# A first stage with filled chains, and eight late tiles scaled by GpSimd instead of VectorE

## The diff under test

The input comes in eight loads of four tiles instead of four loads, and the centroids and Wv are loaded from ScalarE's queue. Statistics are one running list: nine tiles of the next chunk stand between the dependent operations of the chunk at hand, and tiles of the second chunk are normalised between those of the third. The second norm's chain leaves the first stage and is done once, behind the first choosing. GpSimd normalises the last tile of every group of four and VectorE the other three; ScalarE normalises none (it did 3, 3, then 2, 2, 2, then 1, 1, 1 of four). ScalarE's expansion of `lane_neg` is cut into four parts. In the last stage GpSimd scales tiles 24 to 31, each behind one of its first eight scatters.

```diff
-    X_FIRST = 4
+    FILLED = 9
+    LANE_PARTS = 4
+    XG = 4
-    XN_ACT = (3, 2, 1)
+    XN_POOL = 1
@@ sync
-            load_x(0, X_FIRST).then_inc(x_first_in, 16)
-            for c in range(NCH):
-                load_x(X_FIRST if c == 0 else CHUNK[c], CHUNK[c + 1]).then_inc(x_in[c], 16)
-            sp.dma_start(cent_wv[:, 0:E], cent_dram).then_inc(cent_wv_in, 16)
-            sp.dma_start(cent_wv[:, E:E + D], wv_dram).then_inc(cent_wv_in, 16)
+            for i in range(NT // XG):
+                load_x(i * XG, (i + 1) * XG).then_inc(x_in[i], 16)
@@ gpsimd, behind its constants
+            def normalise(gr):
+                pool.wait_ge(rstd_ready, chunk_of(gr * TG) + 1)
+                for t in range((gr + 1) * TG - XN_POOL, (gr + 1) * TG):
+                    last = g.tensor_scalar(xn[:, t, 0:D], x[:, t, :], mean[:, t:t + 1], rstd[:, t:t + 1], ALU.subtract, ALU.mult)
+                last.then_inc(xn_by_pool, 1)
+            for gr in range(NG):
+                normalise(gr)
...
+            def scale_late(t):
+                pool.wait_ge(gather_in[t % AHEAD], 16 * (t // AHEAD + 1))
+                pool.wait_ge(turn_done, t - EARLY + 1)
+                g.tensor_scalar(scaled[:, t % EARLY, :], rows[:, t, 0:D], rows[:, t, AT_C:AT_C + 1], None, ALU.mult).then_inc(scaled_late, 1)
@@ gpsimd, the loop of scatters
                 if EARLY + SCALE_LAG + t < NT:
                     gather(EARLY + SCALE_LAG + t)
+                if EARLY + t < NT:
+                    scale_late(EARLY + t)
@@ scalar
-                a.activation(std[:, :, part], var_e[:, :, part], ACT.Sqrt).then_inc(std_ready, 1)
+                a.activation(std[:, part], var[:, part], ACT.Sqrt, bias=eps_ln[:, 0:1]).then_inc(std_ready, 1)
+            def sqrt_of_second():
+                act.wait_ge(var_2_ready, 1)
+                a.activation(std_2[:, :], var_2[:, :], ACT.Sqrt).then_inc(std_2_ready, 1)
...
+            act.dma_start(cent_wv[:, 0:E], cent_dram).then_inc(cent_wv_in, 16)
+            act.dma_start(cent_wv[:, E:E + D], wv_dram).then_inc(cent_wv_in, 16)
             a.activation(warm[:, :], lane_row[:, 0:1], ACT.Sqrt)
-            expand_lanes()
+            expand_lanes(0)
             sqrt_of(0)
-            normalise(0)
-            normalise(1)
+            expand_lanes(1)
+            expand_lanes(2)
             copy_xnT(0)
             copy_xnT(1)
             sqrt_of(1)
             copy_v(0)
             copy_v(1)
-            normalise(2)
-            normalise(3)
+            expand_lanes(3)
             for gr in range(2, NG + LAG):
                 if gr < NG:
                     copy_xnT(gr)
-                if gr == 3:
+                if gr == 2:
                     sqrt_of(2)
+                    sqrt_of_second()
                     a.activation(warm[:, :], mean[:, 0:1], ACT.Exp, scale=0.0)
-                if gr + 2 < NG:
-                    normalise(gr + 2)
                 for j in range(TG // TB):
                     copy_v((gr - LAG) * TG // TB + j)
@@ vector: rsqrts now of the first norm alone, with fillings
+                next(filling, None)
+                next(filling, None)
+                dve.wait_ge(var_ready, c + 1)
+                v_.tensor_scalar(var_half[:, part], var[:, part], -0.5, -0.5 * EPS_LN, ALU.mult, ALU.add)
+                next(filling, None)
                 dve.wait_ge(std_ready, c + 1)
+                step(v_.reciprocal(rough[:, part], std[:, part]), filling)
+                step(v_.tensor_tensor(nw_a[:, 0:n], rough[:, part], rough[:, part], ALU.mult), filling)
+                step(v_.tensor_tensor(nw_b[:, 0:n], nw_a[:, 0:n], var_half[:, part], ALU.mult), filling)
+                v_.scalar_tensor_tensor(rstd[:, part], nw_b[:, 0:n], 1.5, rough[:, part], ALU.add, ALU.mult).then_inc(rstd_ready, 1)
+                next(filling, None)
...
-            finish(statistics(0))
-            moments(0, nothing)
-            rsqrts(0, nothing)
-            finish(normalise(0))
-            finish(statistics(1))
-            filling = statistics(2)
-            moments(1, filling)
-            rsqrts(1, filling)
-            finish(normalise(1))
-            finish(filling)
-            moments(2, nothing)
-            rsqrts(2, nothing)
+            seen = statistics()
+            some(seen, CHUNK[1])
+            moments(0, seen)
+            rsqrts(0, seen)
+            finish(normalise(0))
+            some(seen, CHUNK[2] - CHUNK[1] - FILLED)
+            moments(1, seen)
+            rsqrts(1, seen)
+            rows_1 = normalise(1)
+            some(rows_1, TG - XN_POOL)
+            finish(seen)
+            moments(2, rows_1)
+            next(rows_1)
+            dve.wait_ge(var_ready, NCH)
+            v_.tensor_scalar(var_2[:, :], var[:, :], 1.0 + EPS_LN, EPS_LN * EPS_LN, ALU.mult, ALU.add).then_inc(var_2_ready, 1)
+            rsqrts(2, rows_1)
+            finish(rows_1)
             finish(normalise(2))
...
-            for c in range(len(CHOOSE) - 2):
+            choose(0)
+            second_norm()
+            for c in range(1, len(CHOOSE) - 2):
                 choose(c)
-            second_norm()
@@ vector, the last stage
-            def scale(t):
+            def add_base(t):
                 dve.wait_ge(gather_in[t % AHEAD], 16 * (t // AHEAD + 1))
-                dve.wait_ge(turn_done, t - EARLY + 1)
-                v_.tensor_scalar(scaled[:, t % EARLY, :], rows[:, t, 0:D], rows[:, t, AT_C:AT_C + 1], None, ALU.mult).then_inc(scaled_late, 1)
+                dve.wait_ge(scaled_late, t - EARLY + 1)
                 v_.tensor_tensor(rows[:, t, 0:D], rows[:, t, 0:D], rows[:, t, ZW:ZB], ALU.add).then_inc(late_ready, 1)
...
-                    scale(s + LOOK + 2)
                     add_base(s + LOOK + 2)
```

More of the change, by code:

```diff
@@ L110, in linear_attention_and_routed_experts @@
         stats = sb("stats", [P, NT, 6])
[L111 to L118, removed]
+        ms_a, ms_b = sb("ms_a", [P, 3, TC]), sb("ms_b", [P, TC])
+        mean, var, var_half = (sb(n, [P, NT]) for n in ("mean", "var", "var_half"))
+        std, rough = sb("std", [P, NT]), sb("rough", [P, NT])
+        nw_a, nw_b = sb("nw_a", [P, TC]), sb("nw_b", [P, TC])
+        rstd = sb("rstd", [P, NT])
+        var_2, var_2_half, std_2, rough_2, sq_2, nw_2, rstd_2 = (
+            sb(n, [P, NT]) for n in ("var_2", "var_2_half", "std_2", "rough_2", "sq_2", "nw_2", "rstd_2"))
         spread = sb("spread", [P, NT])
+        eps_ln = sb("eps_ln", [P, 1])
         warm = sb("warm", [P, 1])
@@ L159, in linear_attention_and_routed_experts @@
         y_own = sb("y_own", [P, 2, D])
-        x_first_in = sem("x_first_in")
-        x_in = [sem(f"x_in{c}") for c in range(NCH)]
+        x_in = [sem(f"x_in{i}") for i in range(NT // XG)]
         cent_wv_in, small_in, bias_in, attw_in, w2_in = (sem(n) for n in ("cent_wv_in", "small_in", "bias_in", "attw_in", "w2_in"))
@@ L174, in linear_attention_and_routed_experts @@
         stat_done, chain, var_ready, std_ready = sem("stat_done"), sem("chain"), sem("var_ready"), sem("std_ready")
-        xn_by_dve, xn_by_act, rstd_ready = sem("xn_by_dve"), sem("xn_by_act"), sem("rstd_ready")
+        xn_by_dve, xn_by_pool, rstd_ready, eps_ready = sem("xn_by_dve"), sem("xn_by_pool"), sem("rstd_ready"), sem("eps_ready")
+        var_2_ready, std_2_ready = sem("var_2_ready"), sem("std_2_ready")
         xt_done, xnT_ready = sem("xt_done"), sem("xnT_ready")
@@ L274, in _ @@
             sp.wait_ge(meta_ready, 2)
-            sp.wait_ge(xn_by_act, NG)
+            sp.wait_ge(xn_by_pool, NG)
             sp.wait_ge(xn_by_dve, NG)
@@ L320, in _ @@
             g.memset(ident[:, :], 0.0).then_inc(const_step, 1)
+            g.memset(eps_ln[:, :], EPS_LN).then_inc(eps_ready, 1)
             g.memset(head_mask[:, :], 1.0).then_inc(const_step, 1)
@@ L417, in copy_xnT, with expand_lanes @@
                 a.activation(xnT[:, gr * TG * P:(gr + 1) * TG * P], bank[gr % 2][:, :], ACT.Copy).then_inc(xnT_ready, 1)
[L419 to L428, removed]
+            def expand_lanes(q):
+                some = slice(q * P // LANE_PARTS, (q + 1) * P // LANE_PARTS)
+                a.activation(lane_neg[:, some, :], lane_row[:, some].unsqueeze(2).to_broadcast([P, P // LANE_PARTS, NT]), ACT.Copy)\
+                 .then_inc(lane_full, 1)
             def copy_v(b):
@@ L434, in copy_v @@
                              bank[2 + b % V_BANKS][:, 0:TB * (E + D)].rearrange("p (j d) -> p j d", j=TB), ACT.Copy).then_inc(v_copied, 1)
+            act.dma_start(cent_wv[:, 0:E], cent_dram).then_inc(cent_wv_in, 16)
+            act.dma_start(cent_wv[:, E:E + D], wv_dram).then_inc(cent_wv_in, 16)
             act.wait_ge(rows_ready, 1)
             a.activation(warm[:, :], lane_row[:, 0:1], ACT.Sqrt)
-            expand_lanes()
+            expand_lanes(0)
+            act.wait_ge(eps_ready, 1)
             sqrt_of(0)
-            normalise(0)
-            normalise(1)
+            expand_lanes(1)
+            expand_lanes(2)
```

(68 more changed lines are left out.)

## The program it belongs to

```python
xn = layernorm(x)                                  # eps 1e-5
# linear attention, 16 heads of 8 features
q, k, v = elu(xn @ Wq.T) + 1, elu(xn @ Wk.T) + 1, xn @ Wv.T
kv, k_sum = einsum('bnhd,bnhm->bhdm', k, v), k.sum(axis=1)
att = (einsum('bnhd,bhdm->bnhm', q, kv) / (einsum('bnhd,bhd->bnh', q, k_sum) + 1e-6)) @ Wo.T
# routed experts: each token goes to one of 8
aff = xn @ centroids.T
e = argmax(aff);  alpha = sigmoid(aff[e])
h = relu((layernorm(xn) * ln_g[e] + ln_b[e]) @ w1[e].T + b1[e])
y = xn + h @ w2[e].T + b2[e]
out = x + att + alpha * y + (1 - alpha) * xn
```

## Baseline

| | before |
|---|---|
| time, median of 3 runs | 166.6 us (166.12 to 166.93) |
| the profiled execution's own time | 166.79 us |
| its span | 165.1 us |
| granted TensorE clock, mean | 0.982 of full speed |
| busy: TensorE, VectorE, ScalarE, GpSimd | 139.7, 111.0, 105.7, 113.3 us |
| chain that ended last: TensorE, VectorE, issue, DMA, ScalarE, GpSimd | 66%, 16%, 6%, 4%, 4%, 1% |

### One profiled run, no edit

One profiled execution on the slowest core, in us unless ns is written; L12 is line 12 of the kernel. 1 busy time (PEld: TensorE's weight loads), 2 busy tenths in 40 slices (PEclk: granted clock), 3 DMA queues, 4 the chain that ended last, 5 costly groups with the idle time before them and its releaser, 6 DMA issues.

```text
span 165.1 us, 4618 instructions
## 1 busy us (share of the span) xinstructions
PE 139.7 (85%) x1106; PEld 131.3 (80%) x1106; DVE 111.0 (67%) x395; ACT 105.7 (64%) x332; POOL 113.3 (69%) x132
## 2 busy tenths in 40 slices
PE   0055969799998999999999999798999999999550
PEld 0044969698975888899999999697899999989540
DVE  3899484899986889899357563554467756665031
ACT  8477799799455657665667666546667666565220
POOL 7600000399958879988988768888888888787642
PEclk9999999999999999999999999999999999999975
DMA  4999100199946997777658888778788887543100
GB/s 138 285 297 427 69 0 0 47 340 310 274 93 151 287 322 212 203 172 203 167 134 251 262 280 189 184 194 187 159 176 169 175 166 169 96 36 52 64 16 32
DMA packets 26921, 28.83 MB, mean 175 GB/s; under 512 B 2960, under 2 KB 20880, under 8 KB 26768
## 3 DMA queue, kind: packets, MB, share of 16 engines
q1 hardware_dynamic: 22032, 23.76, 47.0%
q0 software_dynamic: 4864, 4.79, 18.6%
HBM read 17.92 MB, written 10.62 MB: 173 GB/s over the span
## 4 chain that ended last, share of the span: by engine, by line
PE 66%; DVE 16%; issue 6%; DMA 4%; ACT 4%; DVEq 1%; POOL 1%; SPq 1%; ACTq 0%
PE bank L638 21%; PE bank L650 21%; PE bank L603 5%; DMA x<-in_x 4%; PE bank L620 4%; PE bank L593 3%; PE bank L611 3%; PE bank L539 3%; DVE stats L700 2%; PE bank L630 2%; DVE lane_neg L837 2%; PE bank L530 2%; ACT hT L492 2%; DVE kv_all L885 2%; ACT L454 1%
## 5 line engine op out<-in xcount | busy, mean ns | idle before, releaser
L492 ACT ACTIVATE hT<-bank,b 128x128 f32<-128x128 f32 x156 | 44.6, 369 | 28.6 <-PE bank L638 23.1
L650 PE MATMUL bank<-w,hT 128*128 x312 | 43.5, 283 | 5.9 <-ACT hT L492 5.5
L650 PEld LDWEIGHTS bank<-w,hT 128*128 128x128 f32 x312 | 38.5, 194 | 7.6 <-issue 7.4
L370 POOL DMA_INDIRECT out<-rows,token_at x24 | 38.1, 1588 | 8.2 <-issue 6.4
L638 PE MATMUL bank<-zT,feat_k 128*128 128x128 f32 x312 | 41.3, 275 | 0.0
L638 PEld LDWEIGHTS bank<-zT,feat_k 128*128 128x128 f32 x312 | 37.9, 192 | 0.0
L386 POOL TENSOR_TENSOR feat_k<-feat_k,k_exp 128x256 f32<-128x256 f32 x16 | 14.4, 919 | 26.2 <-ACT k_exp L471 25.7
L357 POOL DMA_INDIRECT rows<-z_rows,token_at x24 | 24.2, 1010 | 4.4 <-issue 4.4
L943 DVE TENSOR_SCALAR zT<-xn,ln_g,ln_b 128x128 f32 x39 | 14.9, 382 | 9.3 <-issue 8.4
L958 DVE SCALAR_TENSOR_TENSOR rows<-y_own,weight,rows 128x128 f32 x39 | 14.2, 363 | 7.6 <-DVE y_own L950 4.1
L948 DVE TENSOR_TENSOR weight<-own,rows 128x1 f32<-128x1 f32 x39 | 6.5, 166 | 18.5 <-PE bank L650 12.2
(11 more groups left out here) (115 smaller groups left out, 249.7 us busy)
## 6 DMA issues: line engine op xcount, KB each, us to landing
feat_k<-in_w1T SPq DMA_DIRECT2D x39, 256.0 KB
z_rows<-xn SPq DMA_DIRECT2D x4, 528.0 KB, 5.9
z_base_rows<-xn SPq DMA_DIRECT2D x8, 264.0 KB
w<-in_w2T SPq DMA_DIRECT2D x1, 2048.0 KB, 10.6
out<-x SPq DMA_DIRECT2D x8, 256.0 KB
z_base_rows<-x SPq DMA_DIRECT2D x16, 128.0 KB
x<-in_x SPq DMA_DIRECT2D x2, 768.0 KB, 8.0
x<-in_x SPq DMA_DIRECT2D x2, 256.0 KB, 3.0
```

The lines of the kernel that those rows point to most:

```text
L370: g.indirect_dma_start(out=out_rows, out_offset=bass.IndirectOffsetOnAxis(ap=token_at[:, t:t + 1], axis=0), in_=rows[:, t, 0:D], in_offset ...
L492: last = a.activation(hT[:, par, c * P:(c + 1) * P], bank[hidden_bank(s)][:, c * P:(c + 1) * P], ACT.Relu, bias=b1[:, c, bass.ds(e, 1)])
L650: last = t_.matmul(bank[y_bank(s)][:, 0:D], hT[:, par, c * P:(c + 1) * P], w2[:, bass.ds(e * (FC * D) + c * D, D)], start=(c == 0), stop=( ...
```

## Forecast, written ahead of the run

The prediction took a serial chain up to the routing and GpSimd's nearly unbroken queue near the end as bounds. It summed 166.6 - 2.8 (first stage) + 0.8 (late scales) to about 164.6 us, between 162.8 and 166.6.

## Measured

New time over old: 0.9957, so close to no change.

| | before | changed |
|---|---|---|
| time, median of 15 runs each | 166.85 us (166.12 to 167.08) | 166.01 us (165.84 to 166.39) |
| the profiled execution, its span | 166.79 us, 165.1 us | 165.93 us, 164.2 us |
| busy: TensorE, VectorE, ScalarE, GpSimd | 139.7, 111.0, 105.7, 113.3 us | 138.8, 111.5, 100.6, 125.9 us |

The ratio is 0.9957, with a 95% interval of 0.9946 to 0.9968: 0.8 us faster by the medians. A gain of 2.0 us was forecast (166.6 to 164.6). The experiments further down were measured apart from this, the first four on one chip and the last two on another, each beside the kernel before. The medians given there are over all runs, but the ratios are over the fast runs alone, of which the kernel before has a median of 166.83 us on the first chip (167.62 over all) and 167.0 us on the second.

What follows compares the result with a forecast made beforehand.

Steps and rivals of the forecast that it cites:

- the second choosing starts 2.8 us sooner: First stage: the second choosing, which waited 1.95 us for ScalarE's copies, starts 2.8 us sooner; everything up to the gathers follows.
- the last chunk's tiles come at about 18 us instead of 21.5: First stage: filled chains and an earlier square root let the last chunk's tiles be normalised from about 18 us, not 21.5.
- a late scale costs GpSimd 0.52 us, 4.2 in all, of which 0.8 shows: Last stage: eight scales add 4.2 us to GpSimd's queue; slack at its end absorbs 3.4 us and 0.8 us shows.
- VectorE's eight freed scales are not on the path: Last stage: the eight scales that VectorE no longer does are not on the path; no gain was counted for them.
- The rival, that GpSimd and VectorE hold each other up in the first stage: First stage: eight GpSimd tiles at 0.5 us cost 4.0 us, giving 168.6 us; chance of a slower kernel 0.11.

## Review

### Why the prediction was wrong

**The main cause of the outcome.** GpSimd's queue sets the end of the changed kernel, and the change both started that queue sooner and put more into it. Its first scatter came 1.95 us sooner. From there to the end of the last scatter it took 67.58 us, where the kernel before would have taken 63.09 without its waits for rows, so the eight late scales (GpSimd's scaling of tiles 24 to 31) made it 4.49 us longer. In the kernel before it waited 3.41 us near its end for the finished rows that it scatters, and the late scales took up that slack. So it ended 1.95 - 4.49 + 3.41 = 0.87 us sooner, which is the difference of the two last scatters (163.24 and 162.37); the spans differ by 0.9 us and the medians by 0.84. That the queue is the bound is shown from both sides: doing each late scale twice put the last scatter 4.92 us later and made the kernel 4.7 us slower, and a first stage that let the queue start another 1.26 us sooner put the last scatter 1.14 us sooner and brought 1.2 us (166.01 to 164.84).

**Step by step.**

- That the second choosing starts 2.8 us sooner was the term that was sized wrong, and the main miss: it was 1.96 us. The forecast did name the limit, ScalarE's copies behind the normalised tiles, but it put at nothing that the change moves the 1.28 us load of the Exp table ahead of ScalarE's copies for the third group of four tiles. In the kernel before that load ran at 20.19 us, while VectorE's chain was still to give the next tiles (they came from 21.50); now the chain is ahead, and the load, at 17.43, stands in the limit. With the load moved behind the last copy, the second choosing started 3.52 us sooner than in the kernel before, and 1.56 us sooner than in the changed one (0.19 of it was there at the last chunk's reciprocal already). So the estimate, which had no load in it, was itself too low, by 0.5 to 0.7 us, and by luck that hid part of the load's cost: the term missed by 0.84 us where the load cost 1.4 to 1.6. The Trainium skill, in "ScalarE: Activation LUTs" (What ACT_TABLE_LOAD costs), gives about 1.28 us for the load and 1.38 more for a drain. The load is 1.28 us here too; no drain is to be seen, since ScalarE stands 0.01 us before the load and 0.02 us behind it, so the measured 1.28 decides.
- That the last chunk's tiles come at about 18 us instead of 21.5 was off by 0.8 us: they came at 18.78.
- That a late scale costs GpSimd 0.52 us, 4.2 in all, of which 0.8 shows, was right in mechanism and a little low: 4.49 us, or 0.56 each, of which 1.1 us showed. With the late scales moved to GpSimd in the kernel before, and nothing else changed, the kernel was 1.1 us slower (ratio 1.0065, 1.0015 to 1.0115).
- That VectorE's eight freed scales are not on the path held: with VectorE scaling as before and GpSimd doing eight useless operations, the time was 165.97 us. What the forecast did not see is that the last row was finished 8.1 us sooner (153.88 instead of 162.00); as the queue ended later still, this brought nothing.
- The rival, that GpSimd and VectorE hold each other up in the first stage, cost little. VectorE's normalised tiles came every 0.29 us instead of 0.27, for the last nine 0.3 us (2.65 against 2.39), and not the 4.0 us that the rival needed. GpSimd's took 0.84 us each, against 0.62 for its scales later; but a scale is a multiplication alone and a normalised tile a subtraction and a multiplication, so what part of that is due to VectorE isn't shown.
- The forecast also started from 166.6 us where 15 runs gave 166.85. Of the 1.4 us between 164.6 and 166.01, 0.25 is that, 0.84 the first stage's term, and 0.3 the late scales'.

**What the late scales cost.** They were the half of the change that lost. With the changed first stage and VectorE scaling as before, the kernel took 165.29 us, 0.9863 of the kernel before (0.977 to 0.9955), where the whole change gave 0.9957; with no late scale on either engine it took 165.44 us, a ratio of 0.9853 (0.9741 to 0.9965). So they cost 0.6 to 0.7 us by the medians and 1.6 to 1.7 us by the ratios, and the wide intervals leave the size open. Neither time is near the 161.5 us that a GpSimd queue shorter by 4.5 us would allow, because with a short queue the expert steps have gaps of several microseconds. These don't come from VectorE's scales, for they are there without them, and in the kernel before those scales ran from 119.1 to 132.8 us, where it has no gap. In the kernel before and in the one without late scales the last row comes 65.3 and 65.8 us behind the first scatter (68.3 with the changed first stage alone, in a profile of that kernel's longest run), in all five with extra work on GpSimd 58.8 to 59.1.

The traces show where the gaps lie, though not why. From the first scatter on, in the three kernels without extra work, every distance of over 2.7 us between two finished rows falls either among GpSimd's first eight scatters, which alternate with gathers and have no scale between them, or behind the first of its last eight scatters, the plain ones (`scatter_whole`, without an addition), which follow one another every 1.27 us instead of every 1.86. In the sixteen scatters between, no distance is over 2.34 us. In the five with extra work none is over 2.65 us from the first scatter on, and at most one row is still to come when the plain scatters begin; without it five or six are. So the extra work may help by spacing the queue out and by keeping the plain scatters behind the steps. No run tests this, and the cause is open.

### What to carry to other kernels

Before work moves to an engine that looks 69% busy, follow its queue to the last instruction: if only its last few entries wait, the slack is the sum of those waits (beyond the usual 0.30 us between two scatters), and all beyond it shows at the end. When one stage is made faster, look for what used to hide in its waits, here a table load, and price it as part of the new limit. A data-ready time far ahead of the last instruction that uses it (153.88 against 161.41) says which queue to shorten, but what that buys has to be measured: here taking 4.5 us out of it brought 0.6 to 0.7 us in the medians and 1.6 to 1.7 us in the ratios, as other waits came up. And when the chain of work that ended last passes from one engine to another, check in the source that the second engine's result is what the first waited for.

### What was not expected of the hardware

The gaps in the expert steps come and go with work on GpSimd that the steps do not need: the last finished row came 65.3 and 65.8 us behind the first scatter where GpSimd's queue had no extra work, and 58.8 to 59.1 us behind it in five kernels where it had eight or sixteen operations more, useful or not. In such a gap VectorE and ScalarE both went on at 155.06 us, after 2.75 and 4.89 us of idle time, with a releaser that the profile can't name. ScalarE's gap began at 150.17 us, behind GpSimd's first plain scatter, at 147.75.
